# Graph attention on one core: query tiles of 32 against four key ranges, with float32 scores on eight parts of the array

**Profile.** The page is one execution under the profiler, slowest core; times in us unless marked ns, Lnnn a source line. Parts: engine busy times, 40 slices in busy tenths (PEclk is TensorE's granted clock), DMA queues, the critical chain, the costliest instruction groups (busy, mean ns, idle before and its releaser), DMA issues. The chain is left out here.

```text
span 3577.3 us, 66205 instructions
## 1 busy us (share of the span) xinstructions
PE 3303.3 (92%) x19712; PEld 2275.4 (64%) x19712; DVE 2573.0 (72%) x4024; ACT 2157.0 (60%) x3892; POOL 426.0 (12%) x684
## 2 busy tenths in 40 slices
PE   1688889999999999999999999999999899699999
PEld 1455556666666666666666666666666444388887
DVE  3566667776777677677767767776777466699996
ACT  2455556776777677667767766776677422355553
POOL 2111111111111111111111111111000000000000
PEclk9789999999999999999999999999999899899999
DMA  8999998889889888888898898888887434377775
GB/s 220 241 262 261 267 273 244 236 244 248 236 238 242 231 244 236 239 234 242 237 250 238 237 254 225 232 240 236 224 226 212 105 104 117 104 184 182 181 176 129
DMA packets 407340, 780.92 MB, mean 218 GB/s; under 512 B 217312, under 2 KB 258272, under 8 KB 369888
## 3 DMA queue, kind: packets, MB, share of 16 engines
q1 hardware_dynamic: 377872, 658.18, 67.5%
q0 software_dynamic: 28928, 118.51, 13.1%
q10 hardware_dynamic: 464, 3.15, 0.3%
HBM read 429.39 MB, written 81.79 MB: 143 GB/s over the span
## 5 line engine op out<-in xcount | busy, mean ns | idle before, releaser
L414 PE MATMUL ps<-k_st,q_st 128*128 128x512 f32 x4096 | 1361.0, 434 | 106.9 <-DVE cmax L741 33.8
L546 ACT ACTIVATE pt_sb<-pt 128x512 f32<-128x512 f32 x1024 | 605.8, 592 | 877.2 <-PE pt L435 877.0
L452 PE MATMUL po<-ptx,v_st 128*64 128x256 f32 x4096 | 1011.7, 391 | 32.9 <-DMA ptx<-prx 28.0
L455 PE MATMUL po<-pt_sb,v_st 128*64 128x256 f32 x4096 | 1011.9, 391 | 0.0
L741 DVE CUSTOM_DVE_ANT_0 prx<-ps,mask 128x1024 f32<-128x1024 f32 x512 | 627.0, 1225 | 394.5 <-PE ps L414 363.8
L414 PEld LDWEIGHTS ps<-k_st,q_st 128*128 128x128 f32 x4096 | 666.0, 193 | 358.3 <-issue 173.5
L741 DVE CUSTOM_DVE_ANT_0 prt<-ps,mask 128x1024 f32<-128x1024 f32 x512 | 617.3, 1206 | 290.8 <-PE ps L414 280.6
L452 PEld LDWEIGHTS po<-ptx,v_st 128*64 128x64 f32 x4096 | 526.5, 138 | 448.6 <-issue 226.6
L505 DVE STREAM_TRANSPOSE prx<-prx 128x1024 f32<-128x1024 f32 x512 | 635.0, 1240 | 2.4 <-ACT prx L537 2.4
L435 PE MATMUL pt<-ident,prt 128*128 128x128 f32 x4096 | 622.9, 275 | 0.0
L537 ACT ACTIVATE prx<-prx,nmax 128x1024 f32<-128x1024 f32 x512 | 586.9, 1146 | 18.1 <-DVE nmax L498 18.1
(11 more groups left out here) (78 smaller groups left out, 1845.9 us busy)
## 6 DMA issues: line engine op xcount, KB each, us to landing
ptx<-prx SPq DMA_DIRECT2D x2048, 128.0 KB, 2.9
mask<-mask_scr SPq DMA_DIRECT2D x225, 1024.0 KB, 5.7
weights<-in_adj POOLq DMA_DIRECT2D x32, 1024.0 KB, 11.7
mask_scr<-mask SPq DMA_DIRECT2D x64, 512.0 KB, 11.6
weights<-mask_scr POOLq DMA_DIRECT2D x32, 1024.0 KB, 6.5
q_raw<-q_scr SPq DMA_DIRECT2D x256, 64.0 KB, 4.7
k_raw<-in_x2t POOLq DMA_DIRECT2D x112, 128.0 KB, 3.8
k_scr<-k_part POOLq DMA_DIRECT2D x56, 256.0 KB, 4.3
```

Source lines behind the costliest of these rows:

```text
L414: last = pe.matmul(ps[:, i // 2 % 2, i % 2 * CW:(i % 2 + 1) * CW], q_st[:, a, half, b * P:(b + 1) * P], c.k_st[:, ck * CW:(ck + 1) * CW], ...
L452: pe.matmul(po[0:DH, a, 0:ROWS], c.v_st[:, 2 * BK * w + m, :], ptx[:, a, :, :, 32 * x:32 * x + 32].rearrange("p r b n -> p b r n"), start= ...
L455: last = pe.matmul(po[DH:P, a, 0:ROWS], c.v_st[:, 2 * BK * w + BK + m, :], pt_sb[:, (GPB * w + m // TG) % TRING, m % TG, :], start=x == 0, ...
L546: act.activation(pt_sb[:, g % TRING], pt[:, g % 2], ACT.Copy).then_inc(s_pt, 1)
```

**Old kernel.**

| what | before |
|---|---|
| median of 3 runs | 3581.3 us (3577.77 to 3589.04) |
| profiled execution: time / span | 3579.14 us / 3577.3 us |
| busy TensorE (PE) | 3303.3 us, 92% |
| busy weight load (PEld) | 2275.4 us, 64% |
| busy VectorE (DVE) | 2573.0 us, 72% |
| busy ScalarE (ACT) | 2157.0 us, 60% |
| busy GpSimd (POOL) | 426.0 us, 12% |
| granted TensorE clock, mean | 0.97 of full speed |
| DMA bytes moved | 780.92 MB, 218 GB/s |
| largest DMA issues | `ptx<-prx` 2048 of 128 KB; `mask<-mask_scr` 225 of 1024 KB |

**Reference program.**

```python
h = jnp.maximum(_layernorm(x, axis=-1), 0.0)
q = h.reshape(n, 8, -1).transpose(1, 0, 2) * SCALE          # k from x2, vv from v, the same way
scores = jnp.einsum('hnd,hmd->hnm', q, k)
scores = jnp.where(adj > 0, scores, NEG_FILL)
attn = jax.nn.softmax(scores, axis=-1)
x = x + jnp.einsum('hnm,hmd->hnd', attn, vv).transpose(1, 0, 2).reshape(n, -1)
h = jnp.maximum(_layernorm(x, axis=-1), 0.0)
keep = Ab & (jnp.cumsum(Ab, axis=1) <= 64)                  # Ab = adj > 0
x = x + leaky_relu(h @ W_line.T + b_line) + where(cnt > 0, leaky_relu((keep @ h / cnt) @ W_nb.T + b_nb), 0)
```

**Modification.** A step still has 256 queries, now in eight tiles of 32. The 128 partitions of a tile of scores hold the 32 queries once for each of four ranges of 1024 keys. The scores are plain float32 products: for each tile eight matmuls of 64 rows and 32 columns over 512 keys, on the two row halves and four column quarters of the array; keys are no longer split, and both heads' keys and values have a buffer of their own. VectorE's 32x32 transposes cover 768 of 1024 keys of each range and are used where they lie, so the moves between partition quarters go. TensorE transposes the other 256. A row's maximum now lies on four partitions: two small matmuls turn the maxima, VectorE reduces them across the ranges, four small matmuls spread the result, and ScalarE copies it out, once for each cycle of two tiles. The denominators come from a small matmul over the sums, spread by GpSimd. The masks are laid out by range, with four transfers where there was one. In the code, a cycle `k` is two tiles, and `cycle_at` gives the cycle that lies `lag` cycles back.

```diff
+RANGES = 4;  QT = 32;  TW = N // RANGES (1024);  KW = 512;  XW = 768;  TB = 2;  BK = 8;  BURSTS = CYCLES = 4
+T_LAG = 2;  V_LAG = CYCLES + 1;  O_LAG = V_LAG + BURSTS;  ATT_LAG = O_LAG + 1
...
+            def scores(n, s, a, j, m, e):
+                ge(pe, s_msk, n - 1)
...
+                for r in range(RANGES):
+                    for half in range(2):
+                        dims = slice(half * DH, (half + 1) * DH)
+                        last = pe.matmul(ps[QT * r:QT * r + QT, m, half, :], q_st[dims, a, QT * j:QT * j + QT],
+                                         c.k_st[e][dims, r, :], start=True, stop=True)
+                last.then_inc(s_qk, 1)
...
+            def cycle(p, k, e, head=None):                      # TensorE
...
+                    scores(2 * n, s, a, 2 * w, 0, e)
+                u, _, _, _, before = cycle_at(p, k, 1)
+                if before:
+                    pe.wait_ge(s_max, u + 1)
+                    ge(pe, s_nmax, u)
...
+                    for r in range(RANGES):
+                        last = pe.matmul(spread[QT * r:QT * r + QT, 0:2], top[:, (k - 1) % 2, :],
+                                         c.ident[0:DH, 0:2], start=True, stop=True)
+                    last.then_inc(s_spread, 1)
                 if there:
...
+                    scores(2 * n + 1, s, a, 2 * w + 1, 1, e)
...
+                if turning:
+                    pe.wait_ge(s_exp, 2 * u + 2)
+                    ge(pe, s_pt, u)
+                    for m in range(2):
+                        for y in range(TB):
+                            last = pe.matmul(pt[:, m, y, :], pr[a][:, 2 * w + m, XW + y * P:XW + (y + 1) * P],
                                              c.ident[:, :], is_transpose=True, start=True, stop=True)
                     last.then_inc(s_t, 1)
                 for w in range(BURSTS):
...
+                    for x in range(0, BK, 2):
+                        for half in range(2):
+                            if w < BURSTS - 1:
+                                col = QT * (BK * w + x + half)
+                                moving = pr[a][:, :, col:col + QT]
+                            else:
+                                y, r = divmod(x + half, RANGES)
+                                moving = pt_sb[:, a, :, y, QT * r:QT * r + QT]
+                            last = pe.matmul(po[half * DH:(half + 1) * DH, a, 0:ROWS], values[:, BK * w + x + half, :],
+                                             moving, start=w == 0 and x == 0, stop=w == BURSTS - 1 and x == BK - 2)
                     last.then_inc(s_pv, 1)
...
+                    pe.wait_ge(s_msk, 2 * n + 2)
+                    ge(pe, s_nmax, n)
...
+                    for half in range(2):
+                        dims = slice(half * DH, (half + 1) * DH)
+                        last = pe.matmul(ps[0:2, 1, half, 0:DH], cmax[dims, k % 2, :], c.ident[dims, dims],
+                                         start=True, stop=True)
+                    last.then_inc(s_col, 1)
...
+                    for m in range(2):                          # VectorE
+                        j = 2 * w + m
+                        dve.wait_ge(s_qk, 2 * n + m + 1)
...
+                        masked(dve, pr[a][:, j, :], ps[:, m, :, :].rearrange("p h c -> p (h c)"),
+                               mask[RB * a + b][:, j % TPB * TW:(j % TPB + 1) * TW], cmax[:, k % 2, m:m + 1])\
+                            .then_inc(s_msk, 1)
+                u, s, a, w, before = cycle_at(p, k, 1)
+                if before:
+                    for m in range(2):
+                        dve.wait_ge(s_exp, 2 * u + m + 1)
+                        dve.transpose(pr[a][:, 2 * w + m, 0:XW], pr[a][:, 2 * w + m, 0:XW]).then_inc(s_xt, 1)
...
                 if there:
...
+                    dve.wait_ge(s_col, n + 1)
+                    ge(dve, s_spread, n - 1)
+                    dve.tensor_reduce(top[0:2, k % 2, :], ps[0:2, 1, :, 0:DH].rearrange("t h (g i) -> t i h g", i=QT),
+                                      AX.XY, ALU.max, negate=True).then_inc(s_max, 1)
...
+                if before:                                      # ScalarE
+                    act.wait_ge(s_spread, u + 1)
+                    act.activation(nmax[:, (k - 1) % 2, :], spread[:, 0:2], ACT.Copy).then_inc(s_nmax, 1)
+                    act.wait_ge(s_nmax, u + 1)
...
+                        act.activation(pr[a][:, j, :], pr[a][:, j, :], ACT.Exp, bias=nmax[:, (k - 1) % 2, m:m + 1],
+                                       accum_out=rsum[:, a, j:j + 1]).then_inc(s_exp, 1)
...
-            def move_quadrants(p, a, piece):
...
+def cycle_at(p, k, lag):
+    q, w = divmod(k - lag, CYCLES)
+    there = not isinstance(p, int) or 0 <= CPP * p + k - lag < CYCLES * STEPS
+    return CPP * p + k - lag, 2 * p + q, q % 2, w, there
```

More of the change, by code:

```diff
@@ L22 @@
 ROWS = RB * P
-CW = 512
-CPB = N // CW
-CPS = RB * CPB
+RANGES = 4
+QT = P // RANGES
+TW = N // RANGES
+KW = TW // 2
+TILES = ROWS // QT
+TPB = TILES // RB
+CYCLES = TILES // 2
 STEPS = H * N // ROWS
@@ L28 @@
 PAIRS = STEPS // 2
[L29 to L37, removed]
-BURSTS = 4
[L39 to L51, removed]
+CPP = 2 * CYCLES
+XW = 3 * TW // 4
+TB = (TW - XW) // P
+BLOCKS = N // P
+XB = XW // QT
+BURSTS = 4
+BK = BLOCKS // BURSTS
+T_LAG = 2
+V_LAG = CYCLES + 1
+O_LAG = V_LAG + BURSTS
+ATT_LAG = O_LAG + 1
+TAIL = ATT_LAG - CYCLES + 1
 BEHIND = 3
@@ L60 @@
 MASK_PAIRS = NB // MPP
[L61 to L65, removed]
+assert XB == 3 * BK and TB * RANGES == BK and CYCLES == BURSTS and DH * 2 == P
 def ge(eng, sem, value):
@@ L115, in sem @@
         return ctx.enter_context(nc.semaphore(name))
-    c.k_st = sb("k_st", [P, N], FR)
-    c.v_st = sb("v_st", [P, NB, DH], F32)
+    c.k_st = [sb(f"k_st{e}", [P, RANGES, KW], F32) for e in range(2)]
+    c.v_st = [sb(f"v_st{e}", [P, BLOCKS, DH], F32) for e in range(2)]
     c.mask = [sb(f"mask{k}", [P, N], BF16) for k in range(MPP)]
@@ L124, in shared_tensors, with key_halves @@
     c.ident = sb("ident", [P, P], F32)
-    c.fold = sb("fold", [P, P], F32)
+    c.fold = sb("fold", [P, DH], F32)
+    c.delta = sb("delta", [P, QT], F32)
+    c.ones = sb("ones", [P, 1], F32)
     c.s_ident = sem("s_ident")
-    c.s_khi, c.s_ksplit = (sem(f"s_{n}") for n in ("khi", "ksplit"))
     c.masks = MaskSteps(c, sem)
     return c
[L133 to L138, removed]
+def key_halves(x2t, rows):
+    return x2t[rows, :].rearrange("d (a h c) -> h d a c", a=RANGES, h=2)
 class MaskSteps:
@@ L196, in attention_inputs @@
     s_q = [sem(f"s_q{b}") for b in range(QB)]
-    LK = 2
-    s_k0 = [sem(f"s_k0{g}") for g in range(LK)]
-    s_v0 = sem("s_v0")
+    s_k0, s_v0 = sem("s_k0"), sem("s_v0")
     masks = c.masks
@@ L251, in _ @@
         def _(act):
[L252 to L256, removed]
+            for half in range(2):
+                act.dma_start(c.k_st[0][half * DH:(half + 1) * DH], key_halves(x2t, slice(0, DH))[half])\
+                    .then_inc(s_k0, 16)
+            act.dma_start(c.v_st[0][:, :, :], v[0]).then_inc(s_v0, 16)
             act.wait_ge(s_var, 1)
@@ L283, in _ @@
                                base=0, pattern=[[-1, P]], channel_multiplier=1).then_inc(c.s_ident, 1)
[L285 to L297, removed]
             for t in range(2):
                 masks.load(pool, adj, t, t)
-            pool.wait_ge(s_v0, 16)
+            pool.memset(c.fold[:, :], 0.0).then_inc(c.s_ident, 1)
+            pool.memset(c.delta[:, :], 0.0).then_inc(c.s_ident, 1)
+            pool.memset(c.ones[:, :], 1.0).then_inc(c.s_ident, 1)
+            for n, (tile, width, base) in enumerate([(c.fold, DH, 0), (c.fold, DH, -DH)]
+                                                    + [(c.delta, QT, -QT * r) for r in range(RANGES)]):
+                pool.wait_ge(c.s_ident, 5 + n)
+                pool.affine_select(out=tile[:, :], in_=tile[:, :], compare_op=ALU.not_equal, fill=1.0,
+                                   base=base, pattern=[[-1, width]], channel_multiplier=1).then_inc(c.s_ident, 1)
             for t in range(2, PRE_MASKS + 2):
@@ L303, in _ @@
                 masks.load(pool, adj, t, t)
+            pool.wait_ge(s_k0, 32)
+            pool.wait_ge(s_v0, 16)
 def refine_rstd(dve, var, std, rstd, tmp, tmp2, s, count):
@@ L319, in refine_rstd, with attention, sb @@
     link(5)
-def attention(nc, ctx, c, adj, x2t, v, q_scr, mask_scr, k_scr, att_scr, layer_1):
-    def sb(name, shape, dt):
+def attention(nc, ctx, c, adj, x2t, v, q_scr, mask_scr, att_scr, layer_1):
+    def sb(name, shape, dt=F32):
         return ctx.enter_context(nc.sbuf_tensor(name, shape, dt))
@@ L345, in attention @@
[L345 to L359, removed]
@@ L360, in attention @@
-    s_xld = [[sem(f"s_x_moved{a}{piece}") for piece in range(XPIECES)] for a in range(2)]
-    s_qld = [sem(f"s_qld{a}") for a in range(2)]
-    s_qhi, s_qs = sem("s_qhi"), sem("s_qs")
+    q_st = sb("q_st", [P, 2, ROWS])
+    pt_sb = sb("pt_sb", [P, 2, TILES, TB, P])
```

(244 more changed lines are left out.)

224 lines of the change are left out of this document (55 added, 169 removed).

**Outcome.** Change in run time: -2.6%.

The changed kernel took 3484.88 us (3484.1 to 3487.33, four runs) against 3579.53 us before (also four): a ratio of 0.9737, 95% interval 0.971 to 0.9765, or about 95 us less.

The account below looks back on a forecast made before the run. The prediction took TensorE to bound heads two to eight and DMA the first head. Gains of 80 us in the first head and 30 us in the others gave 3581 - 110, about 3470 us, range 3390 to 3640 us.

Parts of the forecast that it names:

- The first head: First head, bound by DMA at about 27 us a step: without the moves, about 22 us a step, 80 us less.
- The other seven heads: Heads two to eight, bound by TensorE: a step goes from 20.3 to 20.0 us, worth 30 us over 112 steps.
- scores, eight parts of the array at once: Score products on TensorE: with all eight array parts working together, two tiles take about 1.9 us a quarter step, as before.
- transposes, four groups of four: TensorE transposes: half go, leaving one group of four at 0.36 us in each quarter step instead of two.
- value products: Value products on TensorE: a burst stays at 1.87 us in each quarter step.
- maxima, fold, changes of shape: TensorE: turning and spreading the maxima, the wider fold and tile shape changes add about 0.7 us a quarter step.
- waits between TensorE and VectorE: Heads two to eight: each engine waits for the other through the maxima, adding 0.6 us a step.
- equally loaded: Heads two to eight: VectorE, at about 4.7 us a quarter step, is as loaded as TensorE, at 4.85 us.
- The strongest way to the other side: Scores: only four of eight array parts work together, 13.7 us a step instead of 6.8; whole time about 4350 us.
- The layers behind: Layers after the heads: their time stays as it was.

**Why the time came out near the forecast, with several terms of the sum off.**

The forecast was about 3470 us, faster by 110 us: 80 from the first head and 30 from the other seven. The kernel took 3484.88 us against 3579.53. In the two profiled executions the start gained 34.5 us and the first head 69.6; the other seven heads lost 4.3 and the layers behind 8.2. So part of the agreement is luck: 34.5 us at the start, which the forecast had at nothing, stand in place of the 30 us of the seven heads, which didn't come.

**The main cause.** The change ends the moves of probabilities between partition quarters, 2 MB in each step of 256 queries (16 transfers of 128 KB). With these moves alone left out of the kernel before, it took 3480.01 us, as fast as the changed kernel; the rest of the change adds up to about nothing. Against that run, the changed kernel gains 27 us at the start and 26 us in the first head, and loses 37 us in heads two to seven, 16 in head eight and 6 in the layers behind.

In the first head the moves shared the DMA engines with the loads and stores of the masks, at a DMA share of 1.00: a mask store of 512 KB took 11.6 us to land, and 4.8 us without them. With the moves' bytes added to the changed kernel, and no computing engine waiting for them, the store took 14.9 us, the first head 377 us instead of 327, and the whole 51 us more. The Trainium skill, DMA: Bandwidth & Descriptors, section Issuing engines are not separate DMA queues, says that transfers issued by different engines run on the same 16 DMA engines and interleave. The trace agrees: with the moves added back on SyncE's queue, adjacency loads on GpSimd's queue took 10.6 us to land instead of 7.2. SyncE's queue, which also issues the mask stores, itself waited 53.7 us for the added moves in the first head, so the share of the DMA engines and the share of that queue's order stay open.

Heads two to seven took 1943 us with and without the added bytes, at a DMA share of 0.86 and 0.35. In the kernel before, leaving out the moves did take 45 us off these heads, at a share of 0.87. There TensorE needed what the moves brought, and keys were reloaded at the ends of heads; which of this made the moves cost there stays open.

**The first head** was forecast to go from 27 us a step to 22, because conversions were added to VectorE's load. It went from 24.8 (396.1 / 16) to 20.4 (326.5 / 16). The cause, the moves' load on DMA, was the right one for most of it: the moves alone are worth 43.5 us (left out of the kernel before) to 50.9 us (added to the changed one). Leaving out the later heads' key splitting and reloading alone gave 9.8 us. What the rest is stays open. On TensorE the idle time in the first head fell from 58.8 to 7.4 us, and its busy time from 337.3 to 319.1 us, at a mean granted clock of 1.00 instead of 0.92. The forecast's step before was too long by 2 us, since its window from 90 us also holds the start. Its step after was too long too: in the changed kernel's first head VectorE is busy 305.8 of 326.5 us with the mask conversions among its work, and most steps take 20.0 to 20.3 us, hardly more than the 20.1 of the later heads. The two errors nearly cancel: 69.6 us measured, 80 forecast.

**The start** wasn't priced at all. The first copy of value products, which marks the first finished step, comes 34.5 us earlier: the first score 14.9 us (121.05 to 106.17), the pipeline behind it 19.6 us. Leaving out the moves alone gave 7.2 us of this, leaving out the splitting of later keys 5.7 us. What the rest is stays open; the order of the first transfers and the lags of the pipeline changed together, and no run took them apart.

**The other seven heads** were forecast to gain 30 us, from 20.3 us a step to 20.0. This step failed in what it compared. 20.3 us was a mean that held two things: steady steps of 19.6 us, and long steps of up to 28.7 us at the ends of the heads, 69 us over heads two to seven. The forecast of 20.0 was for a steady step and measured 20.1. So the steady step lost 0.5 us, about 46 us over 96 steps, and the ends gained about 54 (from 69 us to some 15). With head eight, which lost 12 us, the seven heads moved from 2228.6 to 2232.9 us. That most of the long steps came from the moves is shown: with the moves alone left out of the kernel before, heads two to seven took 1906 us instead of 1951, 45 of the 69 us. With the later heads' key splitting and reloading alone left out, they took 1935.6 us.

**The parts of the step** were off in both directions and cancelled.

| us a step | forecast | measured |
|---|---|---|
| scores, eight parts of the array at once | 7.6 | 7.5 |
| transposes, four groups of four | 1.44 | 2.3 |
| value products | 7.5 | 7.5 |
| maxima, fold, changes of shape | 2.8 | 1.85 |
| waits between TensorE and VectorE | 0.6 | 0.9 |
| sum | 20.0 | 20.1 |

The forecast's products add up to 4.83 us a quarter step, where it went on with 4.85; that is little beside the rest. The 0.9 us measured are what the scores' time grew by, and most of it is waits.

The transposes were priced at 0.36 us for four, from a trace where they stood between score products of the same 128 x 128 shape. Between scores of 64 x 32 and values of 128 x 64 they cost 0.58 us (2.32 / 4), so halving them saved 0.5 us a step and not 1.4. The Trainium skill, TensorEngine Tiling (Array Packing), section Tiling Modes, says that a change of the tiling mode drains TensorE. The trace agrees in direction, with 0.22 us more a group; no run took the drain apart from other causes.

That TensorE and VectorE wait for each other through the maxima held. That they are equally loaded held less well: in a steady step of the changed kernel TensorE is busy 19.9 us and VectorE 17.6, where the forecast had 18.8. With the handling of the maxima left out, the step is 18.26 us, TensorE is busy all of it, and VectorE waits 0.2 us or more in each quarter step.

**The strongest way to the other side**, that only four of the eight parts of the array work together, didn't happen. Without the maxima, a tile's eight float32 products of 512 keys take 0.94 us (7.51 / 8). That is near the 0.86 us of one float32 product of 512 columns in the linear maps (two records, 0.43 us from start to start), so all eight run together. This is what keeps the scores from getting longer.

**The layers behind** were said to stay. From the last copy to the end it took 760.9 us before and 769.1 us after. What these 8 us are stays open; the masks are loaded there in four transfers instead of one.

**What to carry to other kernels.**

Before pricing a change against a mean step, list the single steps: here a mean of 20.3 us was 19.6 us with long ends, and the change made the one worse and the other better. Where a stage runs at a DMA share near 1.00, transfers can cost time though no computing engine waits for them (50.9 us here), and in a stage at 0.86 the same transfers can cost nothing, so saved bytes must be priced stage by stage. And take an operation's price from a place in the trace where its neighbours are those that it will have.

**What the runs showed of the hardware beyond the forecast.**

Four float32 transposes of 128 x 128 cost TensorE 0.36 us between products of the same shape and 0.58 us between products on smaller parts of the array. Eight float32 products of 64 rows and 32 columns, on all eight parts of the array with eight different moving operands, took 0.94 us for 512 columns each.
